# Another sequence of calls in the ending of a fused audio-tower kernel

### What is the reference?

```python
# warp: a two-layer MLP gives each token a length, and a warp takes 750 tokens to 375
h = gelu(gelu(x @ W1 + b1) @ W2 + b2)
new_lens = sigmoid(h @ W3 + b3); new_lens = new_lens / sum(new_lens) * (T / 2)
h = warp(x, new_lens)
# attention on the normalised rows, softmax of q over channels and of k over tokens
q, k, v = split(rmsnorm(layernorm(h)) @ w_qkv)
context = einsum('bhdn,bhen->bhde', softmax([mem_k, k]), [mem_v, v])
h = h + rmsnorm(einsum('bhde,bhdn->bhen', context, softmax(q) * scale) @ w_out + b_out)
# experts: the best of 16 for each token, with a capacity for each expert over all rows
route = argmax(layernorm(h) @ switch_w.T + switch_b)
out = h + where(pos < capacity, expert(route), layernorm(h)) * route_prob
```

### Which lines change?

The calls of the opening and the middle are written out one by one, in the order in which the helper functions gave them. In the ending the same calls stand in another sequence. The diff below shows the endings alone, with row numbers for PRIOR and LAST on both sides (4, 5, 6, 7 for PRIOR - 2 to LAST), and cuts what keeps its place.

VectorE:

```diff
...
+key_sum(5, 4)
 dot3(6, 5, 4)
-key_sum(5, 4)
-probability(4, 3)
 dot3(6, 5, 5)
...
 query_sum(5, 4)
+query_norm(5, 4)
 scan(6, 5)
-query_norm(5, 4)
+probability(4, 3)
 lengths(6, 5)
 warp_weights(6, 5)
+take_m(5, 4)
 keep_base(4, 3)
-take_m(5, 4)
 lower_biases()
...
 residual(5, 4)
+moments2(5, 4)
 xn_lo(6, 5)
-moments2(5, 4)
+normal2(5, 4)
+h1_lower(7, 6, 1)
 bias2(7, 6, 0)
 bias2(7, 6, 1)
-dot3(7, 6, 0)
-normal2(5, 4)
-h1_lower(7, 6, 1)
 key_max(6, 5, 0)
+query_max(6, 5, 0)
+query_max(6, 5, 1)
 take_logits(5, 4)
-query_max(6, 5, 0)
-dot3(7, 6, 1)
-keep_h(6, 5)
+query_max(6, 5, 2)
 bias2(7, 6, 2)
 route(5, 4)
-query_max(6, 5, 1)
+key_max(6, 5, 1)
+query_sum(6, 5)
+key_max(6, 5, 2)
 bias2(7, 6, 3)
-key_max(6, 5, 1)
+place_in_expert(5, 4)
+dot3(7, 6, 0)
+dot3(7, 6, 1)
+bias2(7, 6, 4)
 dot3(7, 6, 2)
-place_in_expert(5, 4)
-key_max(6, 5, 2)
-query_max(6, 5, 2)
 dot3(7, 6, 3)
-bias2(7, 6, 4)
-query_sum(6, 5)
 bias2(7, 6, 5)
+probability(5, 4)
 dot3(7, 6, 4)
...
 warp_weights(7, 6)
-probability(5, 4)
+keep_base(5, 4)
 key_sum(6, 5)
+keep_h(6, 5)
+take_m(6, 5)
 moments1(7, 6)
-take_m(6, 5)
 normal1(7, 6)
+xn_lo(7, 6)
 out_norm(6, 5)
-xn_lo(7, 6)
-keep_base(5, 4)
 residual(6, 5)
+keep_h(7, 6)
+moments2(6, 5)
 query_max(7, 6, 0)
-moments2(6, 5)
-keep_h(7, 6)
 query_max(7, 6, 1)
 normal2(6, 5)
+query_max(7, 6, 2)
 key_max(7, 6, 0)
-query_max(7, 6, 2)
 key_max(7, 6, 1)
 key_max(7, 6, 2)
+key_max(7, 6, 3)
 take_logits(6, 5)
-key_max(7, 6, 3)
 route(6, 5)
...
 key_sum(7, 6)
+probability(6, 5)
 query_norm(7, 6)
 place_in_expert(6, 5)
-probability(6, 5)
+keep_base(6, 5)
 spread_choice(6)
-keep_base(6, 5)
 own_experts(6)
...
 own_tokens(6, 5)
-out_norm(7, 6)
 own_tokens(6, 6)
 own_tokens(6, 7)
-own_tokens(6, 8)
+out_norm(7, 6)
 own_norm2(7, 6)
 residual(7, 6)
+moments2(7, 6)
+own_tokens(6, 8)
+own_norm3(7, 6)
+normal2(7, 6)
 own_tokens(6, 9)
-moments2(7, 6)
 own_tokens(6, 10)
 own_tokens(6, 11)
-own_norm3(7, 6)
-normal2(7, 6)
 own_tokens(6, 12)
...
 own_tokens(6, 14)
+take_logits(7, 6)
 own_tokens(6, 15)
-take_logits(7, 6)
 route(7, 6)
+spread_choice(7)
 own_counts(7, 6)
-spread_choice(7)
 own_experts(7)
...
 own_tokens(7, 4)
-finish_row(6)
 own_tokens(7, 5)
...
 own_tokens(7, 9)
-finish_row(0)
 own_tokens(7, 10)
+probability(7, 6)
 own_tokens(7, 11)
+own_tokens(7, 12)
 place_in_expert(7, 6)
-own_tokens(7, 12)
 own_tokens(7, 13)
 own_tokens(7, 14)
-probability(7, 6)
+own_tokens(7, 15)
+finish_row(6)
+keep_base(7, 6)
+finish_row(0)
 finish_row(1)
-own_tokens(7, 15)
 finish_row(2)
-keep_base(7, 6)
 finish_row(7)
```

TensorE:

```diff
...
 layer1(7, 6, 0, 0)
+layer1(7, 6, 0, 1)
 k_transposed(5, 4, 0)
 k_transposed(5, 4, 1)
-layer1(7, 6, 0, 1)
+k_transposed(5, 4, 2)
 layer1(7, 6, 0, 2)
-k_transposed(5, 4, 2)
 layer1(7, 6, 0, 3)
 context(5, 4)
+layer1(7, 6, 1, 0)
 sums(6, 5)
-layer1(7, 6, 1, 0)
 layer1(7, 6, 1, 1)
+layer1(7, 6, 1, 2)
 q_transposed(5, 4, 0)
 q_transposed(5, 4, 1)
-layer1(7, 6, 1, 2)
 q_transposed(5, 4, 2)
+fold(5, 4, 6)
 layer1(7, 6, 1, 3)
-fold(5, 4, 6)
 warp(6, 5)
...
 values(6, 5, 2)
+xf_transposed(5, 7)
 queries(6, 5, 0)
-xf_transposed(5, 7)
+keys(6, 5, 0)
 queries(6, 5, 1)
-keys(6, 5, 0)
 logits(5, 7)
+queries(6, 5, 2)
 layer2(7, 6, 2)
+keys(6, 5, 1)
+keys(6, 5, 2)
 layer2(7, 6, 3)
 positions(5, 6)
-keys(6, 5, 1)
-queries(6, 5, 2)
-keys(6, 5, 2)
 layer2(7, 6, 4)
...
 context(6, 5)
-warp(7, 6)
 q_transposed(6, 5, 1)
 q_transposed(6, 5, 2)
+warp(7, 6)
 fold(6, 5, 7)
...
 expert_products(0)
+expert_products(1)
 expert_tokens(2)
-expert_products(1)
 queries(7, 6, 0)
...
 expert_tokens(5)
+expert_products(4)
+expert_tokens(6)
+queries(7, 6, 2)
 keys(7, 6, 0)
-queries(7, 6, 2)
-expert_tokens(6)
+xf_transposed(6, None)
+expert_tokens(7)
 keys(7, 6, 1)
-xf_transposed(6, None)
-expert_products(4)
-logits(6, None)
 keys(7, 6, 2)
 keys(7, 6, 3)
-expert_tokens(7)
+logits(6, None)
 expert_products(5)
-values(7, 6, 0)
 expert_products(6)
 expert_products(7)
+values(7, 6, 0)
 values(7, 6, 1)
+positions(6, None)
 k_transposed(7, 6, 0)
 k_transposed(7, 6, 1)
-positions(6, None)
 k_transposed(7, 6, 2)
...
 dense(6, 7)
+xf_transposed(7, None)
 dense(6, 8)
 dense(6, 9)
+logits(7, None)
 dense(6, 10)
-xf_transposed(7, None)
 dense(6, 11)
-logits(7, None)
 dense(6, 12)
 dense(6, 13)
+chosen_on_rows(7)
 dense(6, 14)
-chosen_on_rows(7)
-dense(6, 15)
+dense_bias(7)
 positions(7, None)
-dense_bias(7)
 dense(7, 0)
...
 dense(7, 7)
+dense(6, 15)
 dense(7, 8)
```

ScalarE:

```diff
...
 gelu2(6, 5)
 gelu1(7, 6, 0, 0)
+take_kt(5, 4, 0)
 gelu1(7, 6, 0, 1)
-take_kt(5, 4, 0)
 take_kt(5, 4, 1)
+gelu1(7, 6, 0, 2)
 take_kt(5, 4, 2)
 upper_biases()
-gelu1(7, 6, 0, 2)
+take_ctx(5, 4)
 gelu1(7, 6, 0, 3)
-take_ctx(5, 4)
 gelu1(7, 6, 1, 0)
+gelu1(7, 6, 1, 1)
 take_qt(5, 4, 0)
 take_qt(5, 4, 1)
-gelu1(7, 6, 1, 1)
 take_qt(5, 4, 2)
+h1_upper(7, 6, 0)
 gelu1(7, 6, 1, 2)
-h1_upper(7, 6, 0)
+gelu1(7, 6, 1, 3)
+h1_upper(7, 6, 1)
 take_h(6, 5)
-gelu1(7, 6, 1, 3)
 xn_hi(6, 5)
-h1_upper(7, 6, 1)
+take_v(6, 5, 0)
+take_v(6, 5, 1)
+take_v(6, 5, 2)
+memory_keys(6, 0)
+take_xft(5, 4)
+memory_keys(6, 1)
 gelu2(7, 0)
-take_v(6, 5, 0)
-memory_keys(6, 0)
 gelu2(7, 1)
-take_v(6, 5, 1)
-take_xft(5, 4)
+memory_keys(6, 2)
+query_exp(6, 0)
+query_exp(6, 1)
+query_exp(6, 2)
+memory_keys(6, 3)
+route_exp(5, 4)
 key_exp(6, 5, 0)
-take_v(6, 5, 2)
-query_exp(6, 0)
+key_exp(6, 5, 1)
+key_exp(6, 5, 2)
 gelu2(7, 2)
-memory_keys(6, 1)
-memory_keys(6, 2)
 gelu2(7, 3)
-route_exp(5, 4)
-query_exp(6, 1)
-key_exp(6, 5, 1)
-query_exp(6, 2)
-key_exp(6, 5, 2)
 gelu2(7, 4)
-memory_keys(6, 3)
 gelu2(7, 5)
...
 take_kt(6, 5, 2)
+take_ctx(6, 5)
 take_qt(6, 5, 0)
-take_ctx(6, 5)
-take_h(7, 6)
 take_qt(6, 5, 1)
 take_qt(6, 5, 2)
+take_h(7, 6)
 take_tokens(0)
 take_tokens(1)
+xn_hi(7, 6)
 memory_keys(7, 0)
-xn_hi(7, 6)
+take_outputs(0)
 take_tokens(2)
-take_outputs(0)
+take_tokens(3)
 take_outputs(1)
-take_tokens(3)
+take_outputs(2)
 take_tokens(4)
+take_tokens(5)
 memory_keys(7, 1)
-take_outputs(2)
+take_tokens(6)
+memory_keys(7, 2)
 query_exp(7, 0)
-take_tokens(5)
 query_exp(7, 1)
-memory_keys(7, 2)
 take_outputs(3)
+memory_keys(7, 3)
 take_xft(6, 5)
+query_exp(7, 2)
+take_outputs(4)
 key_exp(7, 6, 0)
 key_exp(7, 6, 1)
-memory_keys(7, 3)
-take_tokens(6)
 key_exp(7, 6, 2)
-take_outputs(4)
-query_exp(7, 2)
-key_exp(7, 6, 3)
 take_tokens(7)
 take_outputs(6)
+route_exp(6, 5)
+key_exp(7, 6, 3)
 take_v(7, 6, 0)
...
 take_kt(7, 6, 2)
-route_exp(6, 5)
 take_v(7, 6, 2)
...
 take_qt(7, 6, 2)
-root_table()
 own_root2(7, 6)
...
 route_exp(7, 6)
+root_table()
```

GpSimd:

```diff
...
+scatter(4, 3)
 sigmoid_pow(6, 5)
-scatter(4, 3)
 norm1(6, 5)
...
 counts(6, 5)
-fetch(0, 0, 3)
 fetch(1, 0, 1)
 fetch(1, 1, 3)
-fetch(2, 0, 3)
 fetch(3, 0, 3)
 fetch(4, 0, 3)
+fetch(0, 0, 3)
+fetch(2, 0, 3)
 fetch(5, 0, 3)
```

More of the change, by code:

```diff
@@ L632, in _ @@
-            pipeline(opening, step, ending)
+            differences(0, None)
+            sigmoid_pow(0, None)
+            differences(1, 0)
+            norm1(0, None)
+            sigmoid_pow(1, 0)
+            differences(2, 1)
+            norm1(1, 0)
+            norm2(0, None)
+            norm3(0, None)
+            counts(0, None)
+            sigmoid_pow(2, 1)
+            scatter(0, None)
+            differences(3, 2)
+            norm1(2, 1)
+            norm2(1, 0)
+            norm3(1, 0)
@@ new lines, in _ @@
+            counts(1, 0)
+            sigmoid_pow(3, 2)
+            scatter(1, 0)
+            differences(4, 3)
+            norm1(3, 2)
+            norm2(2, 1)
+            norm3(2, 1)
+            counts(2, 1)
+            sigmoid_pow(4, 3)
+            scatter(2, 1)
+            differences(5, 4)
+            norm1(4, 3)
+            norm2(3, 2)
+            norm3(3, 2)
+            counts(3, 2)
+            sigmoid_pow(5, 4)
+            scatter(3, 2)
+            differences(6, 5)
+            norm1(5, 4)
@@ new lines, in _ @@
+            norm2(4, 3)
+            norm3(4, 3)
+            counts(4, 3)
+            scatter(4, 3)
+            sigmoid_pow(6, 5)
+            norm1(6, 5)
+            norm2(5, 4)
+            norm3(5, 4)
+            counts(5, 4)
+            differences(7, 6)
+            scatter(5, 4)
+            norm1(7, 6)
+            norm2(6, 5)
+            norm3(6, 5)
+            counts(6, 5)
+            fetch(1, 0, 1)
+            fetch(1, 1, 3)
+            fetch(3, 0, 3)
+            fetch(4, 0, 3)
@@ L1028, in _ @@
             act.wait_ge(s_b1, 16)
[L1029 removed]
+            gelu1(0, None, 0, 0)
+            gelu1(0, None, 0, 1)
+            h1_upper_first(0)
+            gelu1(0, None, 0, 2)
+            gelu1(0, None, 0, 3)
+            h1_upper_first(1)
+            gelu1(0, None, 1, 0)
+            gelu1(0, None, 1, 1)
+            gelu1(0, None, 1, 2)
+            x_hi_next(0)
+            gelu1(0, None, 1, 3)
+            gelu1(1, 0, 0, 0)
+            h1_upper(0, None, 1)
@@ new lines, in _ @@
+            gelu2(0, 0)
+            gelu2(0, 1)
+            gelu1(1, 0, 0, 1)
+            gelu1(1, 0, 0, 2)
+            gelu1(1, 0, 0, 3)
+            gelu2(0, 2)
+            h1_upper(1, 0, 0)
```

(540 more changed lines are left out.)

1242 lines of the change are left out of this document (478 added, 764 removed).

### What did one profiled run look like?

How to read it: one execution, slowest core, us unless ns; L and a number is a source line. 1 busy time by engine, 2 the same in 40 slices (tenths; PEclk the granted TensorE clock), 3 DMA queues, 4 the chain that set the end, 5 groups by cost and what they waited for, 6 DMA issues and landing times. The chain is left out here.

```text
span 392.4 us, 7891 instructions
## 1 busy us (share of the span) xinstructions
PE 374.4 (95%) x2702; PEld 327.1 (83%) x2702; DVE 335.1 (85%) x916; ACT 227.2 (58%) x433; POOL 111.8 (28%) x136
## 2 busy tenths in 40 slices
PE   8999899999999999999999999999999989999892
PEld 8887788888889888888988888888887788998892
DVE  4687869969897999799988999899998975888896
ACT  4653369627971699159933994389537743782200
POOL 6121301031152216221522141403330501107880
PEclk9999999999999999999999999999999999999998
DMA  7768002002000110002000200100000070331134
GB/s 222 193 197 272 2 1 85 3 0 82 5 20 3 27 62 22 3 0 85 14 10 1 86 7 15 47 0 3 22 0 0 22 195 7 89 118 33 41 80 126
DMA packets 16406, 21.58 MB, mean 55 GB/s; under 512 B 4930, under 2 KB 11928, under 8 KB 15934
## 3 DMA queue, kind: packets, MB, share of 16 engines
q1 hardware_dynamic: 12398, 18.30, 16.1%
q0 software_dynamic: 2880, 2.35, 2.4%
q10 hardware_dynamic: 1088, 0.42, 0.4%
HBM read 14.40 MB, written 6.62 MB: 54 GB/s over the span
## 5 line engine op out<-in xcount | busy, mean ns | idle before, releaser
L1093 PE MATMUL psB<-W2h,h1l 128*125 128x512 f32 x184 | 74.6, 406 | 0.0
L1094 PE MATMUL psB<-W2l,h1h 128*125 128x512 f32 x184 | 72.5, 394 | 0.0
L1095 PE MATMUL psB<-W2h,h1h 128*125 128x512 f32 x184 | 72.5, 394 | 0.0
L668 ACT ACTIVATE h2b<-h2b 125x512 f32<-125x512 f32 x48 | 30.0, 628 | 30.9 <-DVE h2b L1640 30.5
L1095 PEld LDWEIGHTS psB<-W2h,h1h 128*125 128x125 f32 x184 | 34.1, 185 | 8.5
L1094 PEld LDWEIGHTS psB<-W2l,h1h 128*125 128x125 f32 x184 | 34.2, 186 | 6.9
L1093 PEld LDWEIGHTS psB<-W2h,h1l 128*125 128x125 f32 x184 | 34.2, 186 | 6.9
L1640 DVE TENSOR_TENSOR h2b<-psB,b2r 125x512 f32<-125x512 f32 x48 | 32.8, 685 | 4.5 <-PE psB L1095 4.4
L651 ACT ACTIVATE h<-psA,b1c 128x376 f32<-128x376 f32 x60 | 33.3, 579 | 5.7 <-PE psA L1040 3.9
L1647 DVE CUSTOM_DVE_ANT_0 h2b<-h2b,W3r 125x512 f32<-125x512 f32 x48 | 32.9, 690 | 1.6 <-ACT h2b L668 1.4
L531 POOL TENSOR_TENSOR dx<-xt 125x640 f32<-125x640 f32 x8 | 12.9, 1617 | 64.6 <-PE psC L1118 53.0
(11 more groups left out here) (284 smaller groups left out, 970.0 us busy)
## 6 DMA issues: line engine op xcount, KB each, us to landing
xTf<-in_x_t SPq DMA_DIRECT2D x16, 187.5 KB, 2.5
xt<-in_x SPq DMA_DIRECT2D x8, 336.0 KB
slot_x<-eb_parts SPq DMA_DIRECT2D x2, 960.0 KB, 11.9
basef<-in_L_tok_W SPq DMA_DIRECT2D x4, 256.0 KB, 5.3
ewT<-in_expert_t SPq DMA_DIRECT2D x1, 1024.0 KB, 8.0
ewf<-slot_x SPq DMA_DIRECT2D x2, 480.0 KB, 6.2
h2b<-slot_x SPq DMA_DIRECT2D x2, 480.0 KB, 8.2
slot_y<-h SPq DMA_DIRECT2D x4, 240.0 KB, 2.4
```

The lines of the kernel that those rows point to most:

```text
L668: nc.scalar.activation(slot, slot, ACT.Gelu).then_inc(c_g2.sem, 1)
L1093: mm(ps, lo, W2h[:, k, :], start=k == 0, stop=False)
L1094: mm(ps, hi, W2l[:, k, :], start=False, stop=False)
L1095: last = mm(ps, hi, W2h[:, k, :], start=False, stop=k == HK - 1)
```

### What were the times without the change?

| | before |
|---|---|
| time, median of 3 runs | 393.56 us (393.56 to 394.36) |
| span of the profiled execution | 392.4 us |
| TensorE (PE) busy | 374.4 us, 95% |
| VectorE (DVE) busy | 335.1 us, 85% |
| ScalarE (ACT) busy | 227.2 us, 58% |
| GpSimd (POOL) busy | 111.8 us, 28% |
| mean granted TensorE clock | 0.996 |

### What happened to the run time?

Change in run time: -0.66%.

| | before | after |
|---|---|---|
| time, median | 393.84 us (393.56 to 394.36) | 391.22 us (391.03 to 391.27) |
| ratio, 95% interval | | 0.9934 (0.9921 to 0.9947) |
| span of the profiled execution | 392.4 us | 389.5 us |
| TensorE busy | 374.4 us | 374.1 us |
| VectorE busy | 335.1 us | 333.7 us |

A forecast was written before the change was run, and what follows sets the result against it. VectorE's queue was taken to set the end, so only idle time pays: 0.88 + 0.88 + 0.63 = 2.4 us, against 0.7 us of costs and some of the first 0.88 us kept by TensorE; net about 1.6 us, 392.0 us, range 389.3 to 394.8.

The forecast's parts named there:

- idle time of VectorE is what can be won: In the ending: no work is added or removed, VectorE's queue sets the end, so only its idle time can pay.
- keep_base of row 5 saves 0.88 us: Its three blends at 333.75 us move into VectorE's 4.4 us wait before the layer norm's statistics: 0.88 us saved.
- take_m of row 6 ahead of the statistics costs time: On VectorE, take_m now waits for the fold ahead of moments1: one of three costs, together 0.7 us.
- two more tokens ahead of the attention output close 0.88 us: Two more tokens ahead of the last row's out_norm, and an earlier take_m, should close the 0.88 us wait at 359.54 us.
- three costs of 0.7 us in all: take_m of row 6 waiting, keep_base of row 6 delaying spread_choice, own_norm2 waiting for the square root: 0.7 us estimated.
- the last row's take_m come one token earlier: On VectorE in the ending: with two more tokens ahead of out_norm, it should close the 0.88 us wait at 359.54 us.
- own_counts behind spread_choice closes 0.63 us: In the ending, own_counts now stands behind spread_choice, which should close VectorE's 0.63 us wait at 373.04 us.
- keep_base of row 6 ahead of spread_choice costs time: On VectorE in the ending, keep_base of row 6 delays spread_choice: one of three costs, together 0.7 us.
- the square root's table costs nothing without its early call: No time expected for this table: after a Gelu to Exp switch, row 7's sigmoid came with only 0.44 us of waiting.
- regrouped gelu and exp calls might delay row 7: Part of the strongest opposing case, 395.5 us: they delay row 7's second-layer matmuls; chance of slower 0.22.
- eight late finish_row calls might crowd the stores: Part of the strongest opposing case, 395.5 us: eight stores crowding at the end cost one more microsecond; chance of slower 0.22.

### Why the direction was right and part of the sum wrong

The main cause of the 2.6 us is two chains between engines that got shorter. In the middle, TensorE turns (transposes) two query tiles of row 6 while it would wait for the warp weights, and no longer between the warp and the fold: that and its two companions alone (ScalarE takes h behind the queries, VectorE takes m ahead of the statistics) made the kernel 1.1 us faster. In the tail, which is all calls from own_experts of row 6 on, the spread of row 7's choice goes out to TensorE before VectorE counts: with the new tail alone the kernel was 1.2 us faster, and 1.0 us of it went when the counting was put ahead of the spread again. Both together measured 391.44 us, against 391.22 us with everything.

- **That idle time of VectorE is what can be won, and that keep_base of row 5 saves 0.88 us when it moves into VectorE's 4.4 us wait ahead of the last row's statistics.** This step failed. Moved by itself it gave 393.87 us against 393.87 us before. The wait ends when TensorE's warp is done and ScalarE has copied h, whatever VectorE does in it, and most of the time that left the stretch behind it came back as waits for TensorE's queries and keys (0.40 and 0.42 us, and 0.34 us ahead of the residual). The prediction had read that TensorE is busy all of 340 to 350 us and took off only a part; all of it had to go.
- **That take_m of row 6 ahead of the statistics costs time.** It did not, in the company in which it was moved. VectorE does wait for the fold there (4.7 us instead of the 4.4 us ahead of the statistics), but the fold, from which m is taken, comes right behind the warp now, and attend, the attention products that wait on TensorE for m, starts 1.3 us sooner after the warp. The prediction costed this move on the engine that waits longer, and not on the one that waits for its result. take_m was run only together with the turned queries, so its own share is not shown.
- **That two more tokens ahead of the attention output close 0.88 us.** The wait closed, but the saving did not arrive: with the new tail, but the counting as before, the kernel took 393.70 us against 393.85 us before. The tokens taken from in front of the two square roots left a wait of 0.27 us at each, and the normalisation of row 7 took 1.10 instead of 0.87 us. The prediction named the first of these waits, as one of three costs of 0.7 us in all, and not the others. It also has the last row's take_m come one token earlier; it stands behind the first token in both kernels.
- **That own_counts behind spread_choice closes 0.63 us.** The mechanism was right and the term too small: putting it back cost 1.0 us, of which 0.64 us were the wait and 0.28 us a longer own_counts. Part of the latter may be chance, as a copy in it ended with an indirect DMA instruction of GpSimd (371.33 and 371.36 us).
- **That keep_base of row 6 ahead of spread_choice costs time.** No such cost shows. In the changed kernel TensorE turns row 6's choice at 352.70 us straight behind the context products, without idle time, while the spread was ready at 352.22 us.
- **That the square root's table costs nothing without its early call.** Right: in the changed kernel the table load (1.28 us) ran at 355.14 us, 4.6 us ahead of the first square root, though no early call stood there. It ran in front of the instruction's wait of 3.35 us for VectorE.
- **That regrouped gelu and exp calls might delay row 7.** They did not: the second layer's last product starts at 310.89 instead of 311.19 us, and with query_sum of row 6 out of the way of the last bias2 the warp of row 7 starts 0.66 us sooner. With query_sum put back ahead of that bias2 the warp and the last finish_row calls came 0.9 us later (392.03 us).
- **That eight late finish_row calls might crowd the stores.** From the last of them to the end of the span it is 5.4 us before, 5.4 us with the new tail alone and 5.6 us in the changed kernel, so at most 0.2 us and not a microsecond.

A loss stands against these: between attend of row 6 and own_experts of row 6 the changed kernel takes 27.12 us and the kernel before 26.57 us. There the products of the last pair of experts wait for a copy out of their bank by VectorE, with 0.19 us of idle time ahead of them; from start to start that step takes 0.57 us (344.78 to 345.35 us), where the first product of a pair otherwise follows in 0.14 us. So the copy accounts for 0.43 of the 0.55 us in the trace; no run moved it. This loss stands against 0.66 us at the warp and 0.48 us in the tail (16.84 us between the two own_experts, 17.32 us with the two chains alone), so that everything but the two chains is worth 0.2 us net.

That the forecast of 392.0 us came within 0.8 us of 391.22 us was partly luck, because errors met: of the sum 0.88 + 0.88 + 0.63 us the first term was worth nothing, the second about 0.1 us and the third 1.0 us, and a chain of 1.1 us was not in the sum.

### What carries over to other kernels?

Before an idle stretch of an engine is filled, ask what ends it: work moved into a hole that another engine ends saves nothing if the engine then waits for that other engine again. The moves that paid sent something out earlier to the engine that would wait for it, or gave that engine work of its own for the wait (two turned tiles ahead of a product whose operand is late). A call taken from in front of a wait must be counted at both ends, since the place that it leaves may have needed it.

### What did the runs show of the hardware that was not expected?

Three numbers per partition can cost VectorE 0.68 us. The small scaling behind the attention output's squares took 0.17 us for row 6 at 332.37 us in the kernel before, but in the kernel with only the tail in the new sequence, with GpSimd issuing indirect DMAs, VectorE shows for row 7

```profile
360.69 0.68 DVE L1789 TENSOR_SCALAR rs<-ss 125x3 f32<-125x3 f32 x1
...
363.89 0.66 DVE L1814 TENSOR_SCALAR rs<-mv 125x3 f32<-125x3 f32 x1
```

and GpSimd in the same kernel

```profile
360.11 1.29 POOL L601 DMA_INDIRECT h<-slot_y,idx_g  x1 [0.30 <-issue]
...
363.29 1.29 POOL L601 DMA_INDIRECT h<-slot_y,idx_g  x1 [0.30 <-issue]
```

Each of the two ends within 0.03 us of the GpSimd instruction (361.37 and 361.40, 364.55 and 364.58 us). In the changed kernel the first of them starts late in GpSimd's instruction, at 359.51 us, and takes 0.23 us, to 359.74 us, where GpSimd's ends at 359.78 us; from one own_experts to the other that kernel needs 16.84 us, and the one with only the new tail 17.32 us. In the kernel before, one such scaling at 365.42 us took 0.17 us beside a GpSimd instruction all the same. What sets the two kinds apart is the moment of the start: the scalings of row 7 and the first copies of own_counts that start 0.57 to 1.03 us into a GpSimd instruction of 1.28 to 1.29 us, 17 in the eight traces, all end 0.02 to 0.04 us ahead of its end, and the three that start 0.23 us into one take 0.17 us. A small maximum (TENSOR_REDUCE) that starts 0.59 us into one, at 370.55 us in the kernel before, takes 0.20 us and is not held. No run took the indirect DMAs away, so the cause is open. The Trainium skill, "SBUF — State Buffer", section "SBUF: two separate sides", tells of a port pair that VectorE, in some of its operations, and GpSimd share as an exclusive lock, held for the whole instruction; the 17 that end with GpSimd's instruction agree with it, the three that start 0.23 us into one do not.

A switch of activation table cost ScalarE its load alone: in the changed kernel a gelu runs from 312.05 to 312.68 us, the load of 1.28 us starts at 312.69 us and the sigmoid's exp at 313.99 us. The Trainium skill, "ScalarE: Activation LUTs", section "What ACT_TABLE_LOAD costs", gives about 1.28 us for the load, and the trace agrees. It adds a drain of about 1.38 us to each switch; the trace shows none.
